# Moving the first normalisation to VectorE and reordering the head, the GpSimd loop and the tail of a gated cross-attention kernel

### What does this kernel compute?

```python
q = layernorm(x) @ Wq.T + bq ; k = ctx @ Wk.T + bk
p = softmax(where(mask, -inf, q @ k.T))
x1 = x + tanh(g_xattn) * ((p @ ctx) @ Wo.T + bo)
y = (layernorm(x1) @ sign(W).T) * scale + bias      # sign: +1 or -1
out = x1 + tanh(g_ffn) * clip(y, -100, 100)
```

### Which lines change?

In the head, x(0) is loaded ahead of ctx(0); both halves of the weight product come ahead of the transposition of ctx(0); VectorE adds eps for group 0 and normalises x(0) as (x - mean) * rstd, without the 1 that the other groups carry, and adds the 1 while it evicts the transposed x(0). GpSimd keeps only the power for that group. TensorE transposes x(0) ahead of the small product for the gates. In the loop, from its second pass on, GpSimd adds bo ahead of the reciprocal deviation of x1, and adds that of the last group in the pass i = 6. VectorE leaves out the sum of group 4 in that pass and makes it after the low part of x1(6) instead. In the tail, GpSimd clips group 5 ahead of rstd of group 6, both transposes of p(7) follow both products of group 6, the last eps is added by VectorE, and one of the last sums is moved up. The declarations of the buffer and of four semaphores are left out here.

```diff
@@ -154,8 +154,8 @@
 
             sp.dma_start(wq_sb[:], wq.rearrange("(c p) d -> p c d", p=P)).then_inc(wq_loaded, 16)
             sp.dma_start(wk_sb[:], wk.rearrange("(c p) d -> p c d", p=P)).then_inc(wk_loaded, 16)
+            load_x(0)
             load_ctx(0)
-            load_x(0)
             sp.dma_start(wo_sb[:], wo.rearrange("(c p) d -> p c d", p=P)).then_inc(wo_loaded, 16)
             sp.dma_start(mask_u8[:], mask.rearrange("(o b) k -> o b k", o=1).to_broadcast([P, B, P])
                          ).then_inc(mask_loaded, 16)
@@ -196,7 +196,7 @@
 
             def normalise_x(g):
 
-                act.wait_ge(nmr_x_done, g + 1)
+                act.wait_ge(nmr_x_done, g)
                 for b in range(GB):
                     r = g * GB + b
                     nc.scalar.activation(xn[:, r], x_sb[:, r], ACT.Identity, scale=rstd_x[:, r:r + 1],
@@ -233,9 +233,9 @@
 
             act.wait_ge(ps_wqk_ready, 1)
             nc.scalar.copy(wqk_hi[:, 0], ps_wqk[0]).then_inc(wqk_hi_ready, 1)
-            evict_cT_hi(0)
             act.wait_ge(ps_wqk_ready, DC)
             nc.scalar.copy(wqk_hi[:, 1], ps_wqk[1]).then_inc(wqk_hi_ready, 1)
+            evict_cT_hi(0)
             act.wait_ge(u_ready, 1)
             act.wait_ge(ps_K0_ready, 1)
             nc.scalar.activation(K_sb[:, 0, 0], ps_K0[0], ACT.Identity, bias=u_col[:, 0:1]).then_inc(K_done, 1)
@@ -283,36 +283,30 @@
                 act.wait_ge(x1T_prod, L + b + 1)
                 nc.scalar.copy(xT[:, 0, :, b * P:(b + 1) * P], last_x1T[b]).then_inc(x1T_hi_done, 1)
 
-            for b in range(GB):
-                r = L * GB + b
-                act.wait_ge(mv_1_done, r + 1)
-                nc.scalar.activation(ve_1[:, r:r + 1], mv_1[:, r, 1:2], ACT.Identity, bias=eps_col[:, 0:1]
-                                     ).then_inc(ve_last_done, 1)
-
         @block.gpsimd
         def _(pool):
             nc.gpsimd.memset(ident[:], 0.0).then_inc(zeroed, 1)
             nc.gpsimd.memset(minus_half[:], -0.5).then_inc(half_ready, 1)
             nc.gpsimd.memset(ones_row[:], 1.0).then_inc(ones_ready, 1)
-            nc.gpsimd.memset(eps_col[:], EPS).then_inc(eps_ready, 1)
             pool.wait_ge(zeroed, 1)
             nc.gpsimd.affine_select(out=ident[:], in_=ident[:], compare_op=ALU.not_equal, fill=1.0, base=0,
                                     pattern=[[-1, P]], channel_multiplier=1).then_inc(ident_ready, 1)
 
             def norm_of_x(g):
+
                 pool.wait_ge(mv_x_done, GB * (g + 1))
                 nc.gpsimd.tensor_scalar(ve_x[:, rows(g)], mv_x[:, rows(g), 1], EPS, None, ALU.add).then_inc(ve_x_done, 1)
-                pool.wait_ge(ve_x_done, g + 1)
+                pool.wait_ge(ve_x_done, g)
                 nc.gpsimd.tensor_tensor(rstd_x[:, rows(g)], ve_x[:, rows(g)], minus_half[:], ALU.pow).then_inc(rstd_x_done, 1)
-                pool.wait_ge(rstd_x_done, g + 1)
+                pool.wait_ge(rstd_x_done, g)
                 nc.gpsimd.tensor_tensor(mr_x[:, rows(g)], mv_x[:, rows(g), 0], rstd_x[:, rows(g)], ALU.mult).then_inc(mr_x_done, 1)
-                pool.wait_ge(mr_x_done, g + 1)
+                pool.wait_ge(mr_x_done, g)
                 nc.gpsimd.tensor_scalar(nmr_x[:, rows(g)], mr_x[:, rows(g)], -1.0, 1.0, ALU.mult, ALU.add
                                         ).then_inc(nmr_x_done, 1)
 
             def normalise_x(g):
 
-                pool.wait_ge(nmr_x_done, g + 1)
+                pool.wait_ge(nmr_x_done, g)
                 for b in range(GB):
                     r = g * GB + b
                     nc.gpsimd.tensor_scalar(xn[:, r], x_sb[:, r], rstd_x[:, r:r + 1], nmr_x[:, r:r + 1],
@@ -326,7 +320,7 @@
 
             def rstd_of_last_x1(b):
                 r = L * GB + b
-                pool.wait_ge(ve_last_done, b + 1)
+                pool.wait_ge(ve_last_done, 1)
                 nc.gpsimd.tensor_tensor(rstd_1[:, r:r + 1], ve_1[:, r:r + 1], minus_half[:, 0:1], ALU.pow
                                         ).then_inc(rstd_1_done, 1)
 
@@ -382,11 +376,11 @@
                     add_bias_of(g, b)
 
             pool.wait_ge(half_ready, 1)
-            norm_of_x(0)
-            normalise_x(0)
-            norm_of_x(1)
+            pool.wait_ge(ve_first_done, 1)
+            nc.gpsimd.tensor_tensor(rstd_x[:, rows(0)], ve_x[:, rows(0)], minus_half[:], ALU.pow).then_inc(rstd_first_done, 1)
             pool.wait_ge(mask_loaded, 16)
             mask_terms(0)
+            norm_of_x(1)
             normalise_x(1)
             pool.wait_ge(tanh_ready, 1)
             pool.wait_ge(bo_loaded, 16)
@@ -402,16 +396,21 @@
                     add_bias(i - 2)
                     if i + 2 < G:
                         norm_of_x(i + 2)
-                rstd_of_x1(i - 1)
-                add_bo(i)
+                if i == 1:
+                    rstd_of_x1(0)
+                    add_bo(1)
+                else:
+                    add_bo(i)
+                    if i == L - 1:
+                        add_bo(L)
+                    rstd_of_x1(i - 1)
                 mask_terms(i + 1)
                 if i in (3, 4):
                     scale_weights(i - 3)
-            add_bo(L)
             add_bias(L - 2)
-            rstd_of_x1(L - 1)
             pool.wait_ge(lim_ready, 2)
             clip(L - 2)
+            rstd_of_x1(L - 1)
             add_x1(L - 2)
             add_bias(L - 1)
             clip(L - 1)
@@ -537,19 +536,26 @@
             for c in range(DC):
                 nc.vector.tensor_scalar(wq_neg[:, c], wq_sb[:, c], -1.0, wq_off[:, c:c + 1], ALU.mult, ALU.add
                                         ).then_inc(wq_neg_ready, 1)
-            stats_x(0)
             dve.wait_ge(wqk_hi_ready, 1)
             nc.vector.tensor_tensor(wqk_lo[:, 0], ps_wqk[0], wqk_hi[:, 0].bitcast(F32), ALU.subtract
                                     ).then_inc(wqk_lo_ready, 1)
-            split_cT(0)
+            stats_x(0)
+            dve.wait_ge(mv_x_done, GB)
+            nc.vector.tensor_scalar(ve_x[:, rows(0)], mv_x[:, rows(0), 1], EPS, None, ALU.add).then_inc(ve_first_done, 1)
             dve.wait_ge(wqk_hi_ready, DC)
             nc.vector.tensor_tensor(wqk_lo[:, 1], ps_wqk[1], wqk_hi[:, 1].bitcast(F32), ALU.subtract
                                     ).then_inc(wqk_lo_ready, 1)
+            split_cT(0)
             dve.wait_ge(ps_u_ready, 1)
             nc.vector.tensor_copy(u_col[:], ps_u).then_inc(u_ready, 1)
+
+            dve.wait_ge(rstd_first_done, 1)
+            for b in range(GB):
+                nc.vector.tensor_scalar(xn[:, b], x_sb[:, b], mv_x[:, b, 0:1], rstd_x[:, b:b + 1], ALU.subtract, ALU.mult
+                                        ).then_inc(xn_first_done, 1)
             stats_x(1)
             dve.wait_ge(xT_prod, 1)
-            nc.vector.tensor_copy(xT[:, 0], ps_xT).then_inc(xT_done, 1)
+            nc.vector.tensor_scalar(xT[:, 0], ps_xT, 1.0, None, ALU.add).then_inc(xT_done, 1)
             dve.wait_ge(woT_hi_ready, 1)
             nc.vector.scalar_tensor_tensor(out=woT_lo[:], in0=by_chunk(z_bank), scalar=tanh_g[:, 0:1],
                                            in1=woT_hi[:].bitcast(F32), op0=ALU.mult, op1=ALU.subtract
@@ -573,13 +579,14 @@
                 if i >= 2:
                     clip_y(i - 2)
                 scale_y(i - 1)
-                if i >= 2:
+                if 2 <= i < L - 1:
                     add_x1(i - 2)
                 if i + 3 < G:
                     stats_x(i + 3)
             residual(L - 1)
             stats_x1(L - 1)
             split_x1T(L - 1)
+            add_x1(L - 3)
             mask_and_min(L)
             dve.wait_ge(rstd_1_done, L)
             for b in range(GB):
@@ -598,14 +605,16 @@
                 stats_last_x1(b)
             for b in range(GB):
                 aggregate_last_x1(b)
+            dve.wait_ge(mv_1_done, GB * G)
+            nc.vector.tensor_scalar(ve_1[:, rows(L)], mv_1[:, rows(L), 1], EPS, None, ALU.add).then_inc(ve_last_done, 1)
             dve.wait_ge(pool_clip_done, 2 * GB)
             nc.vector.tensor_tensor(out_sb[:, rows(L - 1)], y_clip[:, (L - 1) % 2], x1_sb[:, rows(L - 1)], ALU.add
                                     ).then_inc(out_done, 1)
             last_y(0)
             clip_last(0)
             last_y(1)
+            add_last_x1(0)
             clip_last(1)
-            add_last_x1(0)
             add_last_x1(1)
 
         @block.tensor
@@ -622,7 +631,10 @@
                 return last
 
             def transpose_x(g):
-                pe.wait_ge(xn_done, GB * (g + 1))
+                if g == 0:
+                    pe.wait_ge(xn_first_done, GB)
+                else:
+                    pe.wait_ge(xn_done, GB * g)
                 if g >= 3:
                     pe.wait_ge(x1T_lo_done, g - 2)
                 elif g >= 1:
@@ -682,8 +694,8 @@
                     accumulate(ps_S[b], [(xT[:, g % 2, c, b * P:(b + 1) * P], K_sb[:, g % 2, c, b * P:(b + 1) * P])
```

(15 more changed lines are left out.)

### Where does the old version spend its time?

One profiled execution on the slowest core, in us unless ns is written; L12 is line 12 of the kernel. 1 busy time (PEld: TensorE's weight loads), 2 busy tenths in 40 slices (PEclk: granted clock), 3 DMA queues, 4 the chain that ended last, 5 costly groups with the idle time before them and its releaser, 6 DMA issues.

```text
span 75.4 us, 1597 instructions
## 1 busy us (share of the span) xinstructions
PE 68.4 (91%) x509; PEld 64.1 (85%) x509; DVE 56.2 (75%) x182; ACT 43.3 (57%) x118; POOL 55.4 (73%) x113
## 2 busy tenths in 40 slices
PE   4999969999999999999999999999999998998600
PEld 4997858999999999999999999999999988865400
DVE  0071956993874868998898989899959897578870
ACT  1503326579979639963976495669549607554100
POOL 4000488889889985998699889989952999999700
PEclk9999999999999999999999999999999999999995
DMA  0987999999940000004002100400040004004044
GB/s 3 277 274 250 308 253 297 252 366 358 328 159 20 4 0 4 9 4 135 0 0 78 61 0 9 138 1 0 0 139 0 0 9 139 0 4 139 0 139 139
DMA packets 8228, 8.10 MB, mean 107 GB/s; under 512 B 536, under 2 KB 8092, under 8 KB 8220
## 3 DMA queue, kind: packets, MB, share of 16 engines
q1 hardware_dynamic: 8212, 8.00, 34.1%
q10 hardware_dynamic: 8, 0.00, 0.0%
HBM read 5.90 MB, written 2.10 MB: 106 GB/s over the span
## 4 chain that ended last, share of the span: by engine, by line
PE 58%; POOL 19%; DVE 7%; DMA 7%; issue 3%; SPq 2%; ACT 1%; DVEq 1%; POOLq 0%
PE ps_K L621 11%; PE ps_Z L621 11%; PE ps_xT L616 8%; PE ps_S L621 8%; PE ps_F L621 7%; PE ps_O L696 7%; DMA x_sb<-in_x_dram 7%; POOL xb_sb L373 4%; POOL y_biased L377 4%; PE ps_cT L616 3%; POOL y_clip L350 3%; POOL rstd L325 2%; POOL out_sb L356 2%; PE ps_S L688 2%; POOL xn L318 1%
## 5 line engine op out<-in xcount | busy, mean ns | idle before, releaser
L373 POOL TENSOR_TENSOR xb_sb<-x_sb,bo_g 128x256 f32<-128x256 f32 x16 | 12.8, 821 | 0.1
L377 POOL TENSOR_TENSOR y_biased<-y_scaled,bias_g 128x256 f32<-128x256 f32 x14 | 10.5, 773 | 0.2
L222 ACT ACTIVATE p_sb<-t_sb,smin 128x128 f32<-128x128 f32 x16 | 6.4, 401 | 7.1 <-DVE smin L454 7.1
L621 PE MATMUL ps_Z<-woT_hi,cT_hi 128*128 128x256 f32 x32 | 9.7, 303 | 0.0
L212 ACT ACTIVATE K_sb<-ps_K,u_col 128x256 f32<-128x256 f32 x14 | 5.9, 474 | 6.5 <-PE ps_K L621 6.5
L465 DVE SCALAR_TENSOR_TENSOR x_sb<-ps_O,recip_p,xb_sb 128x256 f32<-128x256 f32 x14 | 6.1, 479 | 4.0 <-PE ps_O L696 4.0
L621 PE MATMUL ps_Z<-woT_hi,cT_lo 128*128 128x256 f32 x32 | 9.0, 283 | 0.0
L621 PE MATMUL ps_K<-cT_hi,wqk_hi 128*128 128x256 f32 x30 | 8.8, 294 | 0.3 <-DVE wqk_lo L546 0.3
L621 PE MATMUL ps_Z<-woT_lo,cT_hi 128*128 128x256 f32 x32 | 9.0, 282 | 0.0
L621 PEld LDWEIGHTS ps_S<-K_sb,xT 128*128 128x128 f32 x64 | 8.1, 191 | 0.8 <-issue 0.4
L621 PE MATMUL ps_S<-K_sb,xT 128*128 128x128 f32 x64 | 8.6, 277 | 0.2 <-ACT K_sb L248 0.2
(11 more groups left out here) (128 smaller groups left out, 204.3 us busy)
## 6 DMA issues: line engine op xcount, KB each, us to landing
ctx_sb<-in_ctx_dram SPq DMA_DIRECT2D x8, 256.0 KB, 7.6
x_sb<-in_x_dram SPq DMA_DIRECT2D x8, 256.0 KB, 7.6
out_dram<-out_sb SPq DMA_DIRECT2D x7, 256.0 KB, 2.1
wq_sb<-in_L_xattn_Wq_dram SPq DMA_DIRECT2D x1, 256.0 KB, 2.9
wk_sb<-in_L_xattn_Wk_dram SPq DMA_DIRECT2D x1, 256.0 KB, 3.2
wo_sb<-in_L_xattn_Wo_dram SPq DMA_DIRECT2D x1, 256.0 KB, 5.2
mask_u<-in_mask_BxS_bk_dram SPq DMA_DIRECT2D x1, 256.0 KB, 5.7
w_sb<-in_L_ffn_weights_dram SPq DMA_DIRECT2D x1, 256.0 KB, 6.9
```

Of the source, the lines that this page charges most:

```text
L222: nc.scalar.activation(p_sb[:, g % 2, b], t_sb[:, g % 2, b], ACT.Exp, scale=-1.0, bias=smin[:, r:r + 1], accum_out=psum_p[:, r:r + 1]).the ...
L373: nc.gpsimd.tensor_tensor(xb_sb[:, r], x_sb[:, r], bo_g[:], ALU.add).then_inc(xb_done, 1)
L377: nc.gpsimd.tensor_tensor(y_biased[:, g % 2, b], y_scaled[:, g % 2, b], bias_g[:, 0], ALU.add).then_inc(biased_done, 1)
L621: last = nc.tensor.matmul(dst, lhsT, rhs, start=(n == 0), stop=(n == len(pairs) - 1))
```

### How fast was the old version?

| | before |
|---|---|
| time, median of 3 runs | 77.05 us (76.86 to 77.1) |
| time of the profiled execution | 77.18 us |
| its span | 75.4 us |
| granted TensorE clock, mean | 0.99 |
| PE busy | 68.4 us (91%) |
| VectorE (DVE) busy | 56.2 us (75%) |
| ScalarE (ACT) busy | 43.3 us (57%) |
| GpSimd (POOL) busy | 55.4 us (73%) |
| chain that ended last | PE 58%, POOL 19%, DVE 7%, DMA 7%, issue 3% |

### What was predicted before the run?

It took a chain through x(0) to bound the head, TensorE without gaps the loop, and GpSimd and VectorE the tail: 77.05 - 0.55 (head) - 0.75 (tail) = 75.75 us, predicted as 75.8 us, between 75.2 and 76.5.

### Did it help?

Change in run time: -0.46%.

| | before | after |
|---|---|---|
| time, median of 10 runs each | 77.06 us (76.58 to 77.48) | 76.71 us (76.54 to 77.01) |
| ratio after / before | | 0.9954 (95% interval 0.9932 to 0.9976) |
| time of the profiled execution | 77.18 us | 76.77 us |
| its span | 75.4 us | 74.9 us |

The change makes the kernel faster by 0.35 us, or 0.46%. The forecast was 75.8 us, which is 1.25 us less than the 77.05 us measured of the kernel before at that time.

What follows compares the result with a forecast made beforehand.

Steps and rivals of the forecast that it cites:

- tail term: Tail: without the sum of group 4 ahead of residual(6), the last scaled product starts 0.75 us before 71.48 us.
- head term: Head: xn(0) at 10.5 instead of 11.21 us, of which 0.55 us remains at the first scores and carries through the loop.
- The start of the first scores: End of the head: 0.55 us sooner, after ScalarE's gate chain takes back some of the gain at xn(0).
- The landing of x(0): Start of the head: at 7.26 us before; with x(0) loaded first it stops mattering.
- Adding bo ahead of the reciprocal deviation: Loop, GpSimd: fills its waits for statistics, rstd ends no later after the first passes; no gain and no loss.
- The rival: Loop: rstd behind bo's addition reaches VectorE 0.6 us late, TensorE waits 0.3 us in six passes, 77.6 us; slower: chance 0.04.
- Residual(6): Tail, VectorE: starts near 60.9 us rather than 61.54 us; the transposes of x1(6) follow K(7) directly, 0.5 us sooner.
- VectorE's queue: Tail: allows x1(7) 0.8 us sooner, so the last scaled product starts 0.75 us before 71.48 us.
- GpSimd's last clip: Tail: ends near 69 us instead of 70.0 us, so it doesn't hold VectorE.
- The last sums in the new order: End of the tail: reordering them gives nothing.

Runs made afterwards that it cites:

- both placements: The whole change with the gates' product ahead of x(0)'s transposes and the sum of group 4 behind the last group's mask-and-minimum operations: 76.34 us.

### Why was the prediction wrong?

The main cause of the outcome: the change moved several chains forward, and in the tail almost all of that stopped at VectorE's in-order queue, where the sum of group 4 had been put ahead of the scores of the last group. TensorE had the last scores started 0.88 us sooner than before (63.53 against 64.41 us); VectorE took them 0.30 us sooner (64.86 against 65.16 us). From the first scores, that point is 51.87 us away before and 51.85 us after. With the sum alone put behind these scores it is 51.29 us, and the kernel took 76.28 us instead of 76.71 us. So the step of the prediction that failed is its tail term: 0.75 us were forecast for the last scaled product beyond the head's gain, and it came 0.04 us sooner (58.15 us after the first scores; before, 58.19 us). The head term was missed as well, with 0.28 us in the trace for 0.55 us.

Why 0.35 us are left is known only in part. The traces show 0.28 us ahead of the first scores and 0.06 us behind them. By the times, the kernel with the head alone changed took 77.07 us (77.05 us before), and with loop and tail alone changed 76.85 us (77.04 us before, interval down to no difference), so the division is open.

Point by point:

- **The start of the first scores was said to come 0.55 us sooner; it came 0.28 us sooner.** The path to it was foreseen up to xn(0), the normalised x(0): its reciprocal deviation ended at 9.45 us as forecast, and VectorE had normalised x(0) at 10.41 us, where 10.5 us was forecast. That agreement has luck in it: the low parts ended at 9.52 us and not 9.8 us, and the normalisation took 0.92 us and not 0.7 us. The term was mis-sized behind that. TensorE was idle for only 0.38 us before the transposes of x(0) in the kernel before, and the product ahead of them, the first half of K(0), started only 0.07 us sooner. So about 0.45 us were to be had at the first scores, an estimate from these two numbers. And the small product for the gates, which had run while x(0) was still being normalised, now stood behind the transposes. With it put first again, 0.20 us came back, counted from the high part of the weights, and the kernel took 76.40 us. One execution of each kernel was traced, and the first scores wander by some tenths from one to the next (12.72 to 13.08 us in four traces with the same head), so the 0.28 us are rough.
- **The landing of x(0) was said to stop mattering; it did.** The chain to the first scores begins with the product of the weights now. Another load can take its place: in the trace with the head alone changed, x(1) landed at 10.88 us, ScalarE's normalisation of x(2) came late behind it, and the scores of group 1 were taken 0.30 us later after the first scores than before. In the five other traces of kernels with the changed head it cost nothing.
- **Adding bo ahead of the reciprocal deviation in the loop was said to change nothing; it changed nothing on TensorE's path.** VectorE took the scores of group 6 at 43.06 us after the first scores; before, at 43.03 us. The rival, that TensorE would wait in every pass, did not come.
- **Residual(6) was said to start near 60.9 us, and the transposes behind it 0.5 us sooner; both held.** The residual came at 60.61 us (before, at 61.54 us), 0.65 us of it beyond the head's 0.28 us. The transposes came at 61.66 against 62.48 us, 0.54 us beyond the head's.
- **VectorE's queue was said to allow x1(7), the last group's residual, 0.8 us sooner, and the last scaled product 0.75 us sooner; this failed, with 0.31 us for the first x1(7) and 0.32 us for the last product, nearly all of it the head's.** Two things were missed. First, the moved sum was given no time in its new place, ahead of the last scores. The low part of x1(6) was made only from 63.21 us on, as its high part stood behind both evictions of K(7) on ScalarE (61.86 to 62.70 us), and the sum then took 1.12 us instead of 0.76 us, beside a sum of GpSimd (1.88 us instead of 1.43 us). It ended at 64.94 us. Second, VectorE's sum of group 6 now ran from 69.17 to 69.85 us, when GpSimd wanted to start the last powers. The first of them took 0.93 us instead of 0.57 us and held the last scaled products. Without that sum it took 0.56 us, and the kernel 76.50 us. The other parts of the tail's new order were not tried one by one.
- **GpSimd's last clip was said to end near 69 us; it ended at 68.32 us**, and it didn't hold VectorE. But its early end is what let the sum of group 6 run beside the power.
- **The last sums in the new order were said to bring nothing; they brought nothing.** From the first last scaled product to the end it is 72.74 - 70.31 = 2.43 us after and 73.08 - 70.64 = 2.44 us before.

In the traces these things are of the size of the miss. Counted from the first scores, the last scaled product came 0.39 us sooner than with the whole change when the sum of group 4 was put behind, and 0.34 us sooner without the sum of group 6. With the 0.04 us of the change itself that is 0.77 us, beside the 0.75 us forecast; the two were not tried together, so this sum is an estimate. The sum of group 4 behind and the gates' product first were tried together. Their stretches add up (0.55 us), but the kernel took 76.34 us, and not the 75.97 us that the medians of the two alone (0.43 and 0.31 us less than 76.71 us) would give. Why is open.

The Trainium skill, SBUF — State Buffer, section Who interferes with whom, says that a VectorE instruction with two SBUF inputs contends with a GpSimd instruction that reads SBUF, and that the order of issue decides which of them blocks. The trace agrees: the power started 0.18 us into VectorE's sum, the sum kept its 0.68 us, and the power ended 0.43 us after it (70.28 against 69.85 us) and took 0.37 us longer than its 0.56 us without that sum.

### What carries over to other kernels?

When a piece of work off the critical path is moved out of the way of one thing on an in-order engine, look for what it stands in front of now, with the new times and not the old ones: a sum that nobody waits for belongs behind the next thing that somebody waits for. When two engines' short steps meet at a hand-over (a sum on VectorE, a power on GpSimd), their durations in the trace of before don't hold any longer, so price them at the length that they have beside each other. When an input comes sooner, the gain is bounded by how long the engine that takes it stood idle for it: x(0) was normalised 0.80 us sooner here, but TensorE had waited 0.38 us for it. And before a few tenths are read from two executions, count from a common event: here the first scores moved by some tenths from one execution to the next, while the stretch behind them repeated to 0.01 us in three kernels.

### What was not expected of the hardware?

Two-input sums on VectorE and on GpSimd stretch each other. All uses of the line of VectorE's sums in the loop, first of the kernel before, then of the one after (shortest, median, longest, ns):

```profile
L523 DVE TENSOR_TENSOR out_sb<-y_clip,x_sb x5: 758/777/889, 32.2 to 60.7; 128x512 f32<-128x512 f32 x5
```

```profile
L522 DVE TENSOR_TENSOR out_sb<-y_clip,x_sb x5: 1031/1058/1121, 31.9 to 63.8; 128x512 f32<-128x512 f32 x5
```

The same five sums take 1.06 us instead of 0.78 us. In the new order GpSimd has an instruction with two inputs under way when each of them starts (its addition of the bias, a scaling of the weights or, at the last, its own sum). Before, each of them started while GpSimd was at the mask term, which has one input, and GpSimd's next instruction with two inputs came later. The timelines of one pass, before and after:

```profile
32.17 0.78 DVE L523 TENSOR_TENSOR out_sb<-y_clip,x_sb 128x512 f32<-128x512 f32 x1
32.49 1.73 POOL L377 TENSOR_TENSOR y_biased<-y_scaled,bias_g 128x256 f32<-128x256 f32 x2
```

```profile
31.67 1.88 POOL L371 TENSOR_TENSOR y_biased<-y_scaled,bias_g 128x256 f32<-128x256 f32 x2 [0.98 <-DVE y_scaled L510]
31.89 1.06 DVE L522 TENSOR_TENSOR out_sb<-y_clip,x_sb 128x512 f32<-128x512 f32 x1
```

Where VectorE was first, it kept its 0.78 us and only GpSimd's pair got longer, 1.73 us against the 1.41 us that such a pair takes with no sum beside it (at 47.80 us before). Where GpSimd was first, both got longer, 1.06 and 1.88 us. In the loop it cost nothing: VectorE took the scores of group 6 within 0.03 us of where it took them before, counted from the first scores.

TensorE's first product of the weights took 0.96 us in one execution and 1.48 us in another, with a granted clock of 1.00 recorded in both, as the windows of this stretch show (columns: stretch, length, busy us of PE, PEld, DVE, ACT and POOL, granted clock, DMA share, GB/s). With the whole change:

```profile
5.50:6.50 1.00, 1.00 (x7) 0.89 (x6) 0.00 (x0) 0.00 (x0) 0.00 (x0) 1.00 0.90 285
```

With both placements:

```profile
5.50:6.50 1.00, 1.00 (x5) 0.82 (x4) 0.00 (x0) 0.00 (x0) 0.00 (x0) 1.00 1.12 341
```

Five matmuls ran in this microsecond and not seven, at the same granted clock. Some of them started 0.43 us apart (6.03 and 6.46 us) and not 0.21 us (5.83 and 6.04 us). The same spacing of 0.43 us stands in the trace with loop and tail alone changed (5.53, 5.96, 6.38 and 6.81 us), whose head is that of before, so the new order of the head is not its cause. What causes it stays open.
